# Attention scores of two steps side by side, and two dense units behind them, in the last eight steps of a body

### What does this kernel compute?

```python
def _attention(x, W_q, W_k, W_v, W_o):
    ...
    attn = jax.nn.softmax(scale * jnp.einsum('bnqd,bnkd->bnqk', q, k), axis=-1)
    o = jnp.einsum('bnqk,bnkd->bnqd', attn, v)
    o = o.transpose(0, 2, 1, 3).reshape(b, l, dm)
    return o @ W_o.T

def _swiglu(x, gate_w, hidden_w, out_w, out_b):
    return jax.nn.silu(x @ gate_w.T) * (x @ hidden_w.T) @ out_w.T + out_b
```

### What was edited?

In bodies 1 to 6, steps 24 to 31, an even step now also makes the two scores of the odd step behind it, after its product with values and ahead of its dense unit; the odd step keeps its dense unit alone. ScalarE and VectorE take the exponential and the maximum of the odd step in the even one. On VectorE the product of a hidden unit and the scaling of the finished output half now stand one step earlier in its list, ahead of the next maximum.

```diff
+    JOINED = 24
...
+    def joined(b, step):
+        return 0 < b < LAST and step >= JOINED
...
@@ tensor
-                    elif attend:
+                    elif attend and not (joined(b, step) and step % 2):
                         scores_t(b, g, i)
                         if entry or step + LEAD < STEPS:
                             scores(*ahead(b, step))
...
                         weigh_values(b, g, i // 2 - 1)
+                    if joined(b, step) and step % 2 == 0:
+                        scores_t(b, g, i + 1)
+                        scores(*ahead(b, step + 1))
...
@@ scalar
-                    if attend:
+                    if attend and not (joined(b, step) and step % 2):
                         exp(b, g, i, turn(step, 0) if b == 0 and step >= TURN else ST)
+                    if joined(b, step) and step % 2 == 0:
+                        exp(b, g, i + 1)
...
@@ vector
-                    if attend and (entry or step + LEAD < STEPS):
+                    if attend and (entry or step + LEAD < STEPS) and not (joined(b, step) and step % 2):
                         find_max(*ahead(b, step), turn(step, 1) if b == 0 and step >= TURN else S)
+                    if joined(b, step) and step % 2 == 0:
+                        find_max(*ahead(b, step + 1))
...
-                        if step == 0:
+                        if step == 0 and not joined(b - 1, STEPS - 1):
                             times_hidden(b - 2, 1, 3)
...
-                            if name == "hidden":
+                            if name == "hidden" and not joined(b, step - 1):
                                 times_hidden(b - 1, half, n)
-                            if name == "out" and n == 3:
+                            if name == "out" and n == 3 and not joined(b, step):
+                                scale(b - 1, half, 1)
+                        for name, half, n in unit(step):
+                            if name == "hidden" and joined(b, step):
+                                times_hidden(b - 1, half, n)
+                            if name == "out" and n == 3 and joined(b, step + 1):
                                 scale(b - 1, half, 1)
```

### Where does the old version spend its time?

How to read it: one execution, slowest core, us unless ns; L and a number is a source line. 1 busy time by engine, 2 the same in 40 slices (tenths; PEclk the granted TensorE clock), 3 DMA queues, 4 the chain that set the end, 5 groups by cost and what they waited for, 6 DMA issues and landing times.

```text
span 1129.8 us, 18705 instructions
## 1 busy us (share of the span) xinstructions
PE 1064.7 (94%) x6978; PEld 726.8 (64%) x6978; DVE 717.6 (64%) x1071; ACT 625.3 (55%) x979; POOL 375.0 (33%) x312
## 2 busy tenths in 40 slices
PE   5779999999998889999999999999999999989988
PEld 2137887787865435666666666566666666646778
DVE  1257877676477787666666756766666675665252
ACT  0126776766666666555646645555564664555431
POOL 0024466455430742313212412331321241223233
PEclk9979999999999999999999999999999999999999
DMA  9991111101311532211311221121131122100000
GB/s 337 411 279 61 38 39 38 38 19 39 94 52 43 171 85 72 83 39 48 119 51 39 86 74 53 67 80 39 48 121 49 39 86 75 54 14 2 19 11 19
DMA packets 50137, 88.36 MB, mean 78 GB/s; under 512 B 9144, under 2 KB 21432, under 8 KB 47808
## 3 DMA queue, kind: packets, MB, share of 16 engines
q1 hardware_dynamic: 45568, 82.97, 22.4%
q10 hardware_dynamic: 4480, 4.20, 1.5%
HBM read 63.79 MB, written 23.09 MB: 77 GB/s over the span
## 4 chain that ended last, share of the span: by engine, by line
PE 65%; issue 3%; DVE 3%; ACT 3%; POOL 1%; POOLq 0%; ACTq 0%; DVEq 0%
PE fill_pair L81 13%; PE bank L1316 11%; PE fill_pair L82 10%; PE fill_pair L83 10%; PE score_pair L1304 8%; PE score_pair L1285 5%; PE bank L1324 2%; ACT probs L1572 1%; PE score_pair L81 1%; PE score_pair L83 1%; PE score_pair L82 1%; DVE maxes L1717 1%; DVE act_t_lo L1743 1%; PE bank L1347 1%; PE bank L419 1%
## 5 line engine op out<-in xcount | busy, mean ns | idle before, releaser
L1717 DVE TENSOR_REDUCE maxes<-score_pair 128x2 f32<-128x1024 f32 x238 | 291.5, 1225 | 194.7 <-PE score_pair L1285 193.8
L1572 ACT ACTIVATE probs<-score_pair 128x1024 f32<-128x1024 f32 x250 | 255.3, 1022 | 200.5 <-PE score_pair L1304 200.4
L1888 POOL TENSOR_TENSOR hid_lo<-full_c,hid_hi 128x512 fp32r<-128x512 f32 x64 | 83.3, 1301 | 267.0 <-ACT hid_hi L1595 267.0
L81 PE MATMUL fill_pair<-act_t_hi,wt_hi 128*128 128x256 f32 x512 | 156.8, 306 | 2.4 <-DVE act_t_hi L1694 2.4
L82 PE MATMUL fill_pair<-act_t_lo,wt_hi 128*128 128x256 f32 x512 | 145.2, 284 | 0.0
L83 PE MATMUL fill_pair<-act_t_hi,wt_lo 128*128 128x256 f32 x512 | 144.9, 283 | 0.0
L1316 PE MATMUL bank<-probs,v 128*32 128x512 f32 x1024 | 137.3, 608 | 0.3 <-ACT probs L1572 0.2
L81 PEld LDWEIGHTS fill_pair<-act_t_hi,wt_hi 128*128 128x128 f32 x512 | 98.0, 191 | 60.7 <-issue 57.2
L1304 PE MATMUL score_pair<-stack_q,stack_k 49*128 49x512 f32 x500 | 124.4, 494 | 6.4 <-ACT probs L1572 6.2
L81 PE MATMUL score_pair<-up_hi,h_hi 128*128 128x512 f32 x256 | 104.6, 409 | 1.3 <-POOL h_lo L893 1.3
L83 PE MATMUL score_pair<-up_hi,h_lo 128*128 128x512 f32 x256 | 100.3, 392 | 0.0
(11 more groups left out here) (196 smaller groups left out, 2022.5 us busy)
## 6 DMA issues: line engine op xcount, KB each, us to landing
qk_scratch<-split SPq DMA_DIRECT2D x32, 512.0 KB, 2.8
stack_q<-qk_scratch SPq DMA_DIRECT2D x192, 64.0 KB, 2.2
stack_k<-qk_scratch SPq DMA_DIRECT2D x192, 64.0 KB, 2.2
stage<-wdd_t SPq DMA_DIRECT2D x8, 1024.0 KB, 9.0
stage<-wdu_t SPq DMA_DIRECT2D x8, 1024.0 KB, 11.6
xt<-x_t SPq DMA_DIRECT2D x8, 512.0 KB, 3.9
xres<-x SPq DMA_DIRECT2D x8, 512.0 KB, 5.7
wt_raw<-pieces SPq DMA_DIRECT2D x8, 512.0 KB, 4.5
```

Of the source, the lines that this page charges most:

```text
L81: pe.matmul(out, left[0], right[0], start=start, stop=False)
L1572: act.activation(probs[:, t % 2, 2 * jj:2 * jj + 2, :], pair[:, :, :], ACT.Exp, scale=DH ** -0.5).then_inc(exp_ready, 1)
L1717: dve.tensor_reduce(out[:, :, 4 * jj + t], pair[:, :, :], axis=AX.X, op=ALU.max).then_inc(max_ready, 1)
L1888: pool.tensor_tensor(out, value, hi, ALU.subtract)\
```

### How fast was the old version?

| | |
|---|---|
| time, median of 3 (us) | 1132.87 (1132.84 to 1132.98) |
| profiled execution (us), its span | 1131.66, 1129.8 |
| busy TensorE matmul | 1064.7 us, 94% |
| busy VectorE | 717.6 us, 64% |
| busy ScalarE | 625.3 us, 55% |
| busy GpSimd | 375.0 us, 33% |
| granted TensorE clock | 0.99 |

### Did it help?

The edit hardly moved the run time (+0.44%).

| | before | after |
|---|---|---|
| time, median (us) | 1132.98 | 1137.73 |
| profiled execution's span (us) | 1129.8 | 1135.9 |
| busy TensorE matmul (us) | 1064.7 | 1067.3 |
| busy VectorE (us) | 717.6 | 727.2 |
| granted TensorE clock | 0.99 | 0.989 |

The ratio is 1.0044, 95% interval 1.0034 to 1.0055: slower by 4.75 us of the medians. The times are of five executions each, taken side by side. The profiles are of one execution each, of 1131.66 us before, faster than those five, and 1137.71 us after, so their spans differ by 6.1 us.

The account below looks back on a forecast made before the run. TensorE was taken to bound the last eight steps; 0.19 us saved less 0.12 us of wait leaves 0.07 us a pair, times 4 pairs, times 6 bodies: 1.7 us, so 1132.9 to 1131.2 us, range 1128.8 to 1134.2.

Parts of the forecast that it names:

- only the order on the engines around the scores differs: Engines around TensorE in the last eight steps: only their order was said to differ; no cost was put on it.
- the exponentials stand far enough ahead of the tanh: ScalarE in the joined steps: exponentials said to be far enough ahead of the tanh; no cost was put on it.
- the two waits for emptied banks: TensorE's second scores: transposed wanted 595.76, ready 595.77, no loss; plain wanted 596.10, ready 596.22, 0.12 us of wait.
- The strongest way to slower: Product with values to scores costs a full entry, maximum starts late: a pair loses 0.1 us, time 1135.3 us.
- 0.07 us a pair: Net gain forecast per joined pair on TensorE, times 4 pairs, times 6 bodies: 1.7 us.
- The wait of the second plain scores: TensorE in a joined pair: scores wanted at 596.10, banks free at 596.22 after the maximum, 0.12 us of wait.
- the 0.11 us: Handover added to the end of the exponential or maximum on the shown pair before TensorE's second scores can start.
- the saving of 0.19 us: TensorE, each pair: dense work entered (0.11 us) and left (0.08 us) once instead of twice.

### Why was the prediction wrong?

The kernel was slower by 4.75 us (ratio 1.0044, interval 1.0034 to 1.0055), where about 1.7 us faster had been forecast.

**The main cause.** It lies at the turn from one body to the next, outside the eight steps. These are rows of ScalarE, before (L1572 the exponential of step 30, L1520 the first of the mean squares) and after (L1581 the exponential of step 31, L1529):

```profile
600.23 1.02 ACT L1572 ACTIVATE probs<-score_pair 128x1024 f32<-128x1024 f32 x1 [0.70 <-PE score_pair L1304]
601.15 0.41 ACT L1520 ACTIVATE junk<-xres 128x256 bf16<-128x256 f32 x1
...
603.68 1.03 ACT L1581 ACTIVATE probs<-score_pair 128x1024 f32<-128x1024 f32 x1 [0.63 <-PE score_pair L1310]
604.60 0.41 ACT L1529 ACTIVATE junk<-xres 128x256 bf16<-128x256 f32 x1
```

ScalarE runs its list in order, and the change put the exponential of step 31 into step 30, ahead of four mean squares (2.1 us of ScalarE) for the next body. They then started 3.1 us instead of 1.5 us behind the first scores of step 30 (601.48 and 604.60; before, 599.69 and 601.15). Behind them hang the tanh, the split of the third hidden unit, its rest on GpSimd (the subtraction that makes the low part) and only then the inverse root on GpSimd, and on that the four normalisations of VectorE. These started 3.48 instead of 2.50 us into the next body. At that very moment GpSimd, free of the root, begins the rest of the last hidden unit (1.28 us); both instructions work on SBUF alone, and the first normalisation stands 1.37 us instead of 0.34 us until GpSimd is through. Late start and longer run together push VectorE's maximum of step 1 and its copy of v past the point where TensorE needs them: TensorE waits 0.53 and 0.38 us in step 2 of the body. 5 turns at 0.91 us make 4.55 us.

Runs bear this out. Where the last pair of steps was left as before and the others were joined, the normalisations start and run as before, and a body takes 94.19 us instead of 95.00 (94.12 before). Where the whole change was kept and GpSimd's rest was held back until the normalisations were done, these start as late but take 1.14 us, a body takes 94.17 us and the kernel 1.0003 times the time of before. Where the whole change was kept and the mean squares were put ahead of the exponential of step 31, the normalisations still meet GpSimd, but only 0.23 us late, and a body takes 94.30 us. With the last pair alone joined a body takes 94.94 us, but 0.44 us of that is a wait inside the pair, for a product that stands behind two maxima in that kernel alone. What each leaves at the turn, in the same body of each trace:

| kernel | normalisations start, us into the body | VectorE's extra time there (us) | step 2 (us), lost |
|---|---|---|---|
| before | 2.50 | 0 | 3.67 |
| whole change | 3.48 | 1.02 | 4.58, 0.91 |
| last pair alone joined | 2.93 | 1.03 | 4.05, 0.38 |
| mean squares put ahead | 2.73 | 1.07 | 3.89, 0.22 |
| GpSimd's rest held back | 3.46 | 0.19, the copy of v | 3.74, 0.07 |

In each of the four changed kernels of the table the lateness and the extra time, added and less 1.09 us, give the loss within 0.01 us. The 1.09 us is an estimate fitted to these rows, but it is near what the kernel before shows: VectorE stood idle for 0.42 us ahead of the maximum of step 1, and its copy of v ended 0.67 us ahead of the product that reads it. So VectorE had about 1.1 us of slack at the turn: either delay alone fits into it, and both together don't.

**How VectorE and GpSimd meet.** The first of the four instructions runs from 610.52 to 611.89, GpSimd's from 610.45 to 611.73, and the other three take 0.34 us each. That looks like a block until GpSimd's instruction is through, not like a sharing of speed. The Trainium skill, "SBUF — State Buffer", section "SBUF: two separate sides", states this as a rule: the port pair that VectorE and GpSimd have in common is "an exclusive lock, not a bandwidth split", which whoever comes first holds for its whole instruction; on VectorE's side it is taken by instructions in a two-port mode or, against a GpSimd instruction that reads SBUF, with two SBUF inputs. The trace agrees on the block, with 1.37 us against 0.34; which of the two kinds the normalisation is no run here shows. That the first comer holds is borne out from the other side too. In the kernel before, GpSimd's rest began 0.05 us behind the last normalisation, and it was GpSimd that took longer, 1.44 us instead of 1.28:

```profile
608.62 0.35 DVE L1670 TENSOR_SCALAR split<-xres,rms_a 128x256 f32<-128x256 f32 x1
608.67 1.44 POOL L1888 TENSOR_TENSOR hid_lo<-full_c,hid_hi 128x512 fp32r<-128x512 f32 x1 [1.65 <-ACT hid_hi L1595]
```

Where VectorE reads from PSUM the same GpSimd instruction does nothing to it; these are rows of the kernel before:

```profile
598.16 1.23 DVE L1717 TENSOR_REDUCE maxes<-score_pair 128x2 f32<-128x1024 f32 x1 [1.47 <-PE score_pair L1285]
...
598.69 1.29 POOL L1888 TENSOR_TENSOR hid_lo<-full_c,hid_hi 128x512 fp32r<-128x512 f32 x1 [4.29 <-ACT hid_hi L1595]
```

The maximum has its 1.23 us, though GpSimd works beside it for the last 0.7 us.

**The step of the prediction that failed.** It said that only the order on the engines around the scores differs, and that the exponentials stand far enough ahead of the tanh. That was looked at for a usual pair and not for the last, where four mean squares stand between exponential and tanh. The change of order was put at nothing; at each of five turns it cost 0.91 us in step 2 of the next body, as it moved the normalisations 0.98 us later and onto GpSimd's instruction.

**What held.** TensorE bounds these steps; of the two waits for emptied banks the one of the plain scores, for the maximum, is the one that is left (0.07 us), and the transposed scores don't wait for the exponential. The strongest way to slower had been that going from the product with values to scores costs an entry and that the maximum starts late. Neither came: the scores start 0.99 us behind the product, as the dense matmuls did, and VectorE's product of the dense unit ends (596.62) where the maximum's input arrives (596.60). Its time, 1135.3 us, lay on the right side for another reason; that was luck.

**The gain that was mis-sized.** 0.07 us a pair was forecast; four pairs together gained 0.03 us (22.74 against 22.77 us). Three terms:

- The wait of the second plain scores was put at 0.12 us. It was 0.07, as the maximum hands over to TensorE in 0.05 us; the 0.11 us had been read from scores to maximum, the other way round. But the matmul behind a waited one came 0.44 us instead of 0.33 us later, so the wait cost 0.18 us and ate the saving of 0.19 us in a usual pair (5.56 against 5.58 us).
- In two of four pairs a small transposition stands between the two dense units. There the entry is paid again: 0.46 us from the transposition at 599.86 to the second group at 600.32, where groups follow at 0.36. Before, it stood behind the scores, where an entry was due anyway. Those pairs got slower, 5.97 against 5.95 and 5.65 against 5.59 us. By these terms such a pair should lose about 0.09 us; why it lost less is open.
- The last pair gained 0.09 us. Of that, 0.06 us is a wait at the end of step 31 that is gone: before, the step took 2.36 us in bodies 1 to 5, where the mean squares delay its exponential, and 2.30 us in body 6, which has none. That gain comes from the same move that made the loss.

Open: that the 0.11 us behind the waited scores is a price of the wait was read from the traces alone; no run took the wait away. The kernel without the last pair joined came out at 1.0012 (1.0003 to 1.0022); its bodies account for 0.07 us each, 0.4 us in six, a ratio of 1.0004, near the lower end of that interval.

### What carries over to other kernels?

When a step's work moves within an in-order list, follow what now stands behind it down to the next consumer, above all at the last iteration, where work for the next round is tucked in. Here a GpSimd instruction released a VectorE instruction on SBUF alone, and the next in GpSimd's own list was ready too, so both started within 0.07 us and the one on VectorE stood until GpSimd's was through; look for such pairs before moving either. Add up all that a change delays on one engine before comparing it with the slack there: each delay fitted, and their sum didn't. Count a saved change of matmul kind only where the two units really touch, and take off what a new wait costs with the matmul behind it.

### What did the runs show of the hardware?

- A VectorE normalisation of 128x256 float32, 0.34 us alone, took 1.37 us when it started 0.07 us behind a GpSimd subtraction of 128x512 (1.28 us); a copy of 128x1148 took 0.94 instead of 0.74 us when the same instruction overlapped it. Begun 0.05 us behind a normalisation, the subtraction took 1.44 us and the normalisation 0.35.
- TensorE's plain scores started 0.05 us behind the end of the maximum that freed their banks, and in the joined pairs the next matmul then came 0.10 to 0.11 us later than behind scores that had not waited.
- Of the two waits named in step 2, one was put down to an exponential that the matmul doesn't read; the copy of v on VectorE, done 0.10 us earlier, was what it waited for. In two other kernels, where that copy ended at 613.25 and 612.71, the same matmul started at 613.35 and 612.82, well ahead of the end of that exponential (614.17 and 613.49).
